# Quarter loads listed feature by feature, a projection in 32-column weights with a later turn, and a slot fill that stands later

**Profile.** How to read it: one execution, slowest core, us unless ns; L and a number is a source line. 1 busy time by engine, 2 the same in 40 slices (tenths; PEclk the granted TensorE clock), 3 DMA queues, 4 the chain that set the end, 5 groups by cost and what they waited for, 6 DMA issues and landing times. The chain is left out here.

```text
span 1259.9 us, 37478 instructions
## 1 busy us (share of the span) xinstructions
PE 1035.7 (82%) x13720; PEld 529.7 (42%) x13720; DVE 882.7 (70%) x2392; ACT 725.5 (58%) x947; POOL 317.5 (25%) x466
## 2 busy tenths in 40 slices
PE   4456567787729999999989999989999999987374
PEld 2345334342304454454444454444454453374163
DVE  5425435768719999999979999989999995053343
ACT  4443543332516777776766776766777778915261
POOL 3721553321101021021221021221121121132745
PEclk9768788997959999999989999999999999998787
DMA  9364244443240022022112012212102200036252
GB/s 343 131 203 139 75 145 145 162 150 109 89 166 8 5 78 63 8 74 73 34 50 70 27 42 74 66 29 85 36 21 87 75 12 12 6 91 213 93 190 79
DMA packets 87078, 111.97 MB, mean 89 GB/s; under 512 B 29167, under 2 KB 71173, under 8 KB 86606
## 3 DMA queue, kind: packets, MB, share of 16 engines
q1 hardware_dynamic: 78528, 91.25, 22.8%
q0 software_dynamic: 6144, 16.28, 3.8%
q10 hardware_dynamic: 2220, 1.96, 0.5%
HBM read 58.56 MB, written 47.33 MB: 84 GB/s over the span
## 5 line engine op out<-in xcount | busy, mean ns | idle before, releaser
L1117 ACT ACTIVATE at_e<-at_s 128x1024 f32<-128x1024 f32 (+3 forms) x640 | 539.9, 895 | 224.8 <-PE at_s L1271 224.5
L593 DVE TENSOR_REDUCE pm<-at_b 128x1 f32<-128x512 f32 x714 | 468.9, 685 | 38.8 <-PE at_b L582 36.5
L582 PE MATMUL at_b<-k,q 96*32 96x512 bf16 (+3 forms) x4704 | 386.6, 356 | 15.1 <-DVE pm L594 4.8
L1271 PE MATMUL at_s<-q,k 99*32 99x512 bf16 (+3 forms) x5120 | 355.5, 352 | 11.4 <-issue 7.2
L1244 PE MATMUL at_o<-at_e,v 128*32 128x512 f32 (+3 forms) x2560 | 300.4, 533 | 30.0 <-ACT osb L1108 29.9
L594 DVE CUSTOM_DVE_ANT_0 at_junk<-at_b,maskneg 128x128 bf16<-128x128 f32 (+1 forms) x462 | 220.9, 485 | 50.8 <-issue 35.2
L582 PEld LDWEIGHTS at_b<-k,q 96*32 96x32 bf16 x4704 | 133.2, 96 | 260.1 <-DVE pm L593 115.4
L1089 POOL TENSOR_SCALAR_AFFINE_SELECT at_e<-at_e 128x256 f32<-128x256 f32 x256 | 102.5, 406 | 537.9 <-ACT at_e L1117 535.2
L1271 PEld LDWEIGHTS at_s<-q,k 99*32 99x32 bf16 x5120 | 140.4, 97 | 121.0 <-ACT at_e L1117 35.7
L1244 PEld LDWEIGHTS at_o<-at_e,v 128*32 128x32 f32 x2560 | 83.0, 111 | 70.7 <-ACT osb L1108 33.4
L405 POOL DMA_INDIRECT slots<-X,slot x64 | 62.8, 981 | 46.1 <-DVE slot L362 19.3
(11 more groups left out here) (118 smaller groups left out, 819.6 us busy)
## 6 DMA issues: line engine op xcount, KB each, us to landing
slots<-empty SPq DMA_DIRECT2D x16, 520.0 KB, 8.8
f_xe<-slots SPq DMA_DIRECT2D x14, 520.0 KB, 8.5
q_parts<-pr_parts SPq DMA_DIRECT2D x8, 768.0 KB, 5.5
q<-q_parts SPq DMA_DIRECT2D x32, 192.0 KB
k_parts<-pr_parts SPq DMA_DIRECT2D x8, 768.0 KB, 9.5
k<-k_parts SPq DMA_DIRECT2D x32, 192.0 KB
f_we<-w_t SPq DMA_DIRECT2D x2, 2048.0 KB, 14.9
slot_rows<-f_ye SPq DMA_DIRECT2D x16, 256.0 KB, 2.1
```

What stands on the lines that cost most here:

```text
L582: last = pe.matmul(bank[q:q + cols, 0:width], m.Q[s][0:ROWS, w, h, t % BT * P + q:t % BT * P + q + cols], m.K[s][0:ROWS, c, h, 0:width], s ...
L593: return nc.vector.tensor_reduce(out, bank[:, 0:width], AX.X, ALU.max)
L1117: nc.scalar.activation(ex[n % ERING][:, 2 * half:2 * half + 2, off:WIN], score[half][:, :, off:WIN], ACT.Exp).then_inc(exp_done, 1)
L1271: last = pe.matmul(score[half][k:k + COLS, h, off:WIN], K[s][:, kb // BT, hh, key:key + COLS], Q[s][:, w, hh, off:WIN], start=True, stop=True)
```

**Timings so far.**

| what | us |
|---|---|
| measured, median of 3 (lowest, highest) | 1260.43 (1257.78, 1261.38) |
| profiled execution, its own time | 1261.75 |
| its span | 1259.9 |
| PE busy (matmuls) | 1035.7 (82%) |
| DVE busy | 882.7 (70%) |
| ACT busy | 725.5 (58%) |
| POOL busy | 317.5 (25%) |

**Task.**

```python
x = L0_attn_x                                          # (2, 2048, 256) f32
x = x + 0.5 * ffn(layernorm(x), wg, W, b)              # top-1 routing, 8 experts, 512 slots each
x = x + attention(layernorm(x), Wq, Wkv, Wo)           # 16 heads of 16 features, causal
x = x + 0.5 * ffn(layernorm(x), wg, W, b)
# attention: q = x @ Wq.T, k, v = split(x @ Wkv.T); e = exp(q k^T / 4 - rowmax)
#            out = (e @ v) / (sum(e) + 1e-8) @ Wo.T
# ffn:       out[t] = gate[t] * (W[e] @ x[t] + b[e]), zero for a token past its expert's 512 slots
```

**Patch.** The source of a quarter load is listed with the feature outermost and the part inside it, so that a window's rows stand in another order, the same for q and k. In the projection the turn of block j + 1 moves from before the q matmuls of block j to behind those of k, ScalarE copies the turned block later and normalises block j + 2 at the end of its block, VectorE takes the shift after the second split, and `ones` are laid into V after all blocks. The matmuls of q, k, v and of the score chunks are cut into four of 32 weight columns. The second stage's slots are filled in the first group's step, between the late rows of the maxima and the store of window 2.

```diff
@@ load_quarter
-            eng.dma_start(buf[r0 * DH:(r0 + n) * DH, w, :, :].rearrange("r h t -> r (h t)"), src)\
+            eng.dma_start(buf[r0 * DH:(r0 + n) * DH, w, :, :].rearrange("r h t -> r (h t)"),
+                          src.rearrange("c d x -> d c x"))\
                 .then_inc(m.quarter[s][w], 16)
@@ project, VectorE
                 split(j, 0)
                 maxima(j, min(a + 2, a + b - 1))
+                maxima(j, a + b - 1)
+                split(j, 1)
                 if j + 2 < BLOCKS:
                     mo.shift(dve, j + 2)
-                maxima(j, a + b - 1)
-                split(j, 1)
@@ project, ScalarE
+            for j in range(BLOCKS):
+                if j >= 2:
+                    act.wait_ge(stored[j % 2], j // 2 * (dmas * 16))
+                first_part(j, 0)
+                second_part(j, 0)
+                first_part(j, 1)
+                if j + 1 < BLOCKS:
+                    copy_turned(j + 1)
+                act.wait_ge(v_ready, j + 1)
+                nc.scalar.activation(vals[:, j % 2, :, :], vp[:, :, :], ACT.Copy).then_inc(v_out, 1)
+                second_part(j, 1)
+                if j + 2 < BLOCKS:
+                    normalise(j + 2)
             for s in range(2):
                 nc.scalar.activation(m.V[s][:, :, DH:2 * DH], m.ones_b[:, 0:1].unsqueeze(2)
...
-            for j in range(BLOCKS):
-                if j + 1 < BLOCKS:
-                    copy_turned(j + 1)
-                if j >= 2:
-                    act.wait_ge(stored[j % 2], j // 2 * (dmas * 16))
-                first_part(j, 0)
-                if j + 2 < BLOCKS:
-                    normalise(j + 2)
-                second_part(j, 0)
-                first_part(j, 1)
-                act.wait_ge(v_ready, j + 1)
-                nc.scalar.activation(vals[:, j % 2, :, :], vp[:, :, :], ACT.Copy).then_inc(v_out, 1)
-                second_part(j, 1)
@@ project, TensorE
-                    chunk_scores(pe, m, 0, k, bank[k % 2], 1).then_inc(max_ready, 1)
+                    chunk_scores(pe, m, 0, k, bank[k % 2], 1, COLS).then_inc(max_ready, 1)
...
-                if j + 1 < BLOCKS:
-                    turn(j + 1)
                 for n in range(2):
...
-                            last = pe.matmul(qkp[n][:, co * BLOCK:(co + 1) * BLOCK], w[:, n, c, co * P:(co + 1) * P],
-                                             xt[:, s, c, :], start=(c == 0), stop=(c == KC - 1))
+                            for k in range(0, P, COLS):
+                                last = pe.matmul(qkp[n][k:k + COLS, co * BLOCK:(co + 1) * BLOCK],
+                                                 w[:, n, c, co * P + k:co * P + k + COLS], xt[:, s, c, :],
+                                                 start=(c == 0), stop=(c == KC - 1))
...
+                if j + 1 < BLOCKS:
+                    turn(j + 1)
                 pe.wait_ge(rest1[0], j + 1)
                 for t in range(BT):
                     for c in range(KC):
-                        last = pe.matmul(vp[:, t, :], xt[:, s, c, t * P:(t + 1) * P], w[:, 2, c, :],
-                                         start=(c == 0), stop=(c == KC - 1))
+                        for k in range(0, P, COLS):
+                            last = pe.matmul(vp[k:k + COLS, t, :], xt[:, s, c, t * P + k:t * P + k + COLS], w[:, 2, c, :],
+                                             start=(c == 0), stop=(c == KC - 1))
@@ attend, SyncE
                 max_rows_in(g, s, False)
-                if not first(g):
+                if first(g):
+                    fill_slots(sp, m, m.XS[1], m.filled[1])
+                else:
                     quarter(3)
...
             load_values(0, 1, 1)
-            fill_slots(sp, m, m.XS[1], m.filled[1])
             sp.dma_start(m.wo[:, :, :], io["wo_t"].rearrange("(c p) f -> p c f", p=P)).then_inc(m.wo_loaded, 16)
```

**Predicted.** The prediction saw no single engine as the bound where the change acts, but a standstill behind SyncE's queue. It summed 1260.4 - 29.9 (attention wait) - 9 (loads) - 7 (order) + 1 (small weights) = 1215 us, range 1200 to 1231.

**After the run.** The edit saved 4.1% of the run time.

The changed kernel takes 1208.41 us, median of 4 runs (1205.49 to 1210.32); the kernel before took 1260.84 us in runs beside it. The ratio is 0.9587, with a 95% interval from 0.9558 to 0.9616: about 52 us, 4%, faster. The profiled execution has a span of 1208.5 us against 1259.9 before.

A forecast was written before the change was run, and what follows sets the result against it.

The forecast's parts named there:

- The listing spreads a load over more DMA engines, so that a trio of loads keeps to about 1.9 us of queue: SyncE's queue, second group's quarter loads: features outermost spread each load, so three transfers cost about 1.9 us, not 4.92.
- Eight trios end about 24 us earlier: SyncE's queue in the attention: eight sets of three quarter loads end some 24 us earlier, 8 x (4.92 - 1.89).
- The 29.9 us wait of the attention goes: First group: ScalarE's wait to overwrite `osb` until window 0's store, queued behind the slot fill, lands; all 29.9 us go.
- The moved fill comes back hidden: First group, between late maxima and window 2: the fill's 19.89 us of issue return, hidden in window 2's 12 units.
- The projection wins 9 us by the loads: Projection: TensorE waits 14.0 us in two waits for k's loads; quicker loads save about 9 us.
- The projection wins 7 us by its order, since ScalarE waits for the shift at the block's end: Projection: ScalarE's 33.0 us of mid-block waits for the shift move to the block's end, mostly off the path; 7 us saved.
- The 32-column weights cost about 1 us: Projection, 128 matmuls of q and k: 0.06 us more each, at most 8 us, mostly hidden; 1 us taken.

**Why the prediction was right, and where its steps were off.**

The forecast was 1215 us, faster, within 1200 to 1231; the kernel takes 1208.4 us, 52 us less than before. The main cause is the new listing of the quarter loads' rows. Alone, on the kernel before, it gives 1222.4 us (37 us less); taken out of the changed kernel it gives 1246.8 us (38 us more).

- **The listing spreads a load over more DMA engines, so that a trio of loads keeps to about 1.9 us of queue.** Right as far as the runs show. In the kernel before, five trios in a row took 4.9 to 6.0 us each while the 16 DMA engines had a mean busy share of only 0.23 (314 to 341 us); in the changed one eight took 1.8 to 2.9 us each, with a share of 0.71 (290 to 307 us). By these shares some 3.7 and 11.4 of the 16 engines were at work on average, an estimate. With the old order of rows but every load cut into loads of one part, so that the 16 features come outermost, the waits of 14.0 us for k's loads vanished just the same. The Trainium skill, in "DMA: Bandwidth & Descriptors", section "Why a DMA increments its semaphore by 16 and not by 1", says that a transfer runs on the largest number of engines, up to 16, that divides the slowest dimension longer than 1 of both its sides. By it the loads of 3 and 2 parts would have had 3 and 2 engines and would now have 16, an estimate from that rule. The trace's shares of 0.23 and 0.71 are in line with it, and so is the run with one-part loads, with its time of 1230.8 us; the number of engines of one load was not read off here.
- **Eight trios end about 24 us earlier.** Too large: the queue's loads took from 308.05 to 341.8 us before and from 290.18 to 307.1 after, 33.7 us against 16.9, so 17 us less. The first three trios of before were issued in 1.9 us too; only the later ones were held up. It did no harm, since the store had time to spare.
- **The 29.9 us wait of the attention goes.** Right, but the part that was left out is the clock behind it: TensorE came out of the wait at 0.50 of full speed for 10 us, and the way from window 1's copy to window 2's took 34.6 us against 30.8 without the wait. These 3.75 us were missing from the sum. With the new listing alone a wait of only 2.0 us was left, and even so the same way took 33.2 us, at a granted clock of 0.66 over the first ten.
- **The moved fill comes back hidden.** Right: it was issued in 8.26 us, ahead of a store that was needed only at its end. As a cause it is small. The fill moved alone gave 1250.3 us, 9 us less, since the output weights then took its place as the transfer that waited behind the loads (12.13 us of issue) and 17.5 us of the wait stayed. On top of the new listing it is worth another 7 us (1222.4 against 1215.4); of these the traces show 1.7 us between the attention's start and window 1, and 2.4 from there to window 2.
- **The projection wins 9 us by the loads.** Right: with the listing alone the attention started at 292.59 instead of 302.73 us, 10.1 us earlier, 1.0 of which was there at block 0's copy already. The waits of 14.0 us vanish, but TensorE's waits for the maxima of VectorE grow from 19.7 to 23.4 us.
- **The projection wins 7 us by its order, since ScalarE waits for the shift at the block's end.** Right in kind, and too small. With listing and fill changed and 128-column weights throughout, the new order took the kernel from 1215.4 to 1204.5 us and the attention's start from 292.97 to 281.51: about 11 us. By the copies of the values, blocks 1 and 2 take 1.8 and 4.0 us less of it. There ScalarE's wait for the shift had been on the path. These are lines of block 2 in the old order, with listing and fill changed:

```profile
179.06 2.08 ACT L729 ACTIVATE pr_ring<-X 128x256 f32<-128x256 f32 x4 [5.33 <-DVE X L224]
...
181.99 1.00 ACT L740 ACTIVATE pr_parts<-pr_kp 128x1024 bf16<-128x1024 f32 x1
...
183.12 1.23 DVE L650 SCALAR_TENSOR_TENSOR pr_rest<-pr_kp,pr_parts 128x1024 f32<-128x1024 f32 x1 [3.84 <-ACT pr_parts L740]
...
184.61 0.40 PE L583 MATMUL pr_b<-k,q 96*128 96x256 bf16 x1 [4.99 <-DVE pm L595]
```

ScalarE waits 5.33 us for the shift and so makes k's first part late, VectorE waits 3.84 us for that part before it reads the next scores, and TensorE waits 4.99 us for VectorE to free a bank of scores. Another part of the gain the prediction did not have: before, q's first matmul came behind the turn of block 1, which waited for that block to be normalised, and started at 142.10 us; in the changed kernel it starts at 136.55.

```profile
142.10 4.74 PE L806 MATMUL pr_qp<-pr_xt,w 128*128 128x512 f32 x8
```

```profile
136.55 4.96 PE L806 MATMUL pr_qp<-pr_xt,w 128*32 128x512 f32 x32 [1.21 <-ACT pr_xt L736]
```

- **The 32-column weights cost about 1 us.** Too small: with 128 columns in their place the kernel took 1204.5 us, 3.9 us less by the medians, with intervals that overlap, and the attention started 3.3 us earlier. The price of a matmul was not the reason: thirty-two small ones took 3.64 us, eight large ones 3.67. The forecast had priced q and k alone, though v and the score chunks are cut as well. Most of the difference lies in blocks 3 and 4, which took 18.7 and 20.6 us at granted clocks of 0.91 and 0.92 with small weights and 16.9 and 18.9 us at 1.00 with large ones. Whether the small weights made the clock fall there is not shown.

The sum came out 7 us too high: of that, 3.75 are the clock behind the wait, 2.3 the projection (17.3 us less where 9 + 7 - 1 were taken), 0.6 were there before the projection began, and 0.5 lie in the wait itself. That the projection came so near is in part luck: the order was taken 4 us too low and the small weights 2 to 3 us too low, and the two nearly cancel.

**What to carry to other kernels.**

When a transfer is slow while the DMA engines' mean share is low, look at the outermost dimension of its listing: here 16 rows outermost instead of 3 or 2 halved the time that SyncE spent on the same bytes, with the same number of instructions. A queue in program order hands its backlog to whatever stands next, so a long issue time can be the fault of the transfers ahead of it; moving that one away may only move the wait, as it did with the fill. Price a stall with the stretch behind it, since the clock has to come back too.

**What was not expected of the hardware.**

- Slow loads hold up other transfers too: with the old listing the median store of q's parts landed after 5.5 us and of k's after 9.5 us, with the new listing alone both after 3.6 us. Right behind the old loads the output weights' issue took 12.13 us, and right behind the new ones 1.39 us, in two kernels that differ in the listing alone.
- After 29 us without a matmul the granted clock was 0.50 for the next 10 us and 0.95 in the 10 us after that (379 to 389 us). A wait of 2.0 us, in the kernel with the new listing alone, was followed by a clock of 0.66 over ten us.
- Cutting each matmul into four of 32 weight columns left TensorE's busy time in the projection nearly as it was (125.2 us with 1504 matmuls against 122.8 with 424), but the projection ended 3.3 us later.
